# Attention of a gated block: transposes of P, o and x moved from TensorE to the DMA queue

### Which function is being tuned?

```python
x = x + tanh(g_xattn[0]) * xattn(layernorm(x), ctx, w_q, w_k, w_v, w_o)   # 16 heads of 32, softmax over 77 context rows
x = x + tanh(g_ffn[0]) * ffn(layernorm(x), W_fc, ln_w, ln_b, W_proj)
# xattn: q = x w_q^T, k = ctx w_k^T, v = ctx w_v^T, out = softmax(q k^T / sqrt(32)) v w_o^T
# ffn:   h = x tern(W_fc)^T; h = gelu(h); h = layernorm(h) * ln_w + ln_b; h tern(W_proj)^T
# tern(W) = sign(W) * min(round(|W| / mean|W|), 1)
```

### What was edited?

x is normalised by ScalarE (centred with a negated mean from GpSimd, then scaled), and split in SBUF. P is split in SBUF right after the exponential, o right after its division. The float16 halves are transposed by `dma_start_transpose` on SyncE's queue, four transfers for P, two for o and one for x in each pair. The values are weighed, and o projected, one pair later; each engine has a new order; the ternary weights are made in single steps between GpSimd's new work. In the listing the unrolled first and last pairs and the declarations are left out.

```diff
-            xt = sb(att, "xt", [P, 2, DB, 2 * P], f16)
+            xt = sb(att, "xt", [P, 2, 2, DB, P], f16)
...
-                pr = sb(run, "pr", [P, 2, NJ * P])
+                pr = sb(run, "pr", [P, 2, HS])
+                ph = sb(run, "ph", [P, 2, 2, NJ * P], f16)
+                xhl = sb(run, "xhl", [P, 2, 2, D], f16)
+                ohl = sb(run, "ohl", [P, 2, 2, D], f16)
...
+                        def turn_p(i, s, part):
+                            sp.wait_ge((ph_hi, ph_lo)[part], 2 * i + s + 1)
+                            if i and part == 0:
+                                sp.wait_ge(pv_prod, 2 * i + s - 1)
+                            sp.dma_start_transpose(pt[:, s, part].rearrange("p (j n) -> p j n", j=NJ), ph[:, s, part]).then_inc(p_turned[s], 16)
...
+                            sp.dma_start_transpose(ot[:, s].rearrange("p a k n -> p (a k) n"),
+                                                   ohl[:, s].rearrange("p a n -> p (a n)")).then_inc(o_turned[s], 16)
...
+                            sp.wait_ge(xh_lo, i - 1)
+                            sp.wait_ge(q_prod, 2 * i)
+                            sp.dma_start_transpose(xt[:].rearrange("p a s k n -> p (a s k) n"),
+                                                   xhl[:].rearrange("p a s n -> p (a s n)")).then_inc(x_turned, 16)
...
+                        for i in range(NP + 1):
+                            if i:
+                                turn_p(i - 1, 1, 1)
+                            if i + 4 < NP:
+                                sp.wait_ge(x_in, 16 * i + 32)
+                                load_x(i + 4)
+                            if 1 <= i < PW:
+                                load_sum(2 * i + 1)
+                            if i < NP:
+                                turn_p(i, 0, 0)
+                            if i:
+                                turn_o(i - 1, 0)
+                                turn_o(i - 1, 1)
+                            if i < PW - 1:
+                                load_sum(2 * i + 2)
+                            for c in range(2, NCHUNK):
+                                if NEXT_LOAD[c] == i:
+                                    load_chunk(c)
+                            if i < NP:
+                                turn_p(i, 0, 1)
+                            if i + 2 < NP:
+                                turn_x(i + 2)
+                            elif i < NP:
+                                turn_group(2 * (i + 2 - NP))
+                            if i < NP:
+                                turn_p(i, 1, 0)
...
                         def rstd(i):
                             pool.wait_ge(ve_ready, i + 1)
+                            pool.wait_ge(xn_made, 2 * (i - 2))
+                            g.tensor_tensor(nm[:], mv[:, :, 0], minus[:], ALU.mult).then_inc(nm_ready, 1)
                             g.tensor_tensor(rs[:], ve[:], neg_half[:, 0:2], ALU.pow).then_inc(rs_ready, 1)
...
+                        def x_low(i):
+                            pool.wait_ge(xh_hi, i - 1)
+                            g.tensor_tensor(xhl[:, 1].rearrange("p s n -> p (s n)"), xn[:].rearrange("p s n -> p (s n)"),
+                                            xhl[:, 0].rearrange("p s n -> p (s n)"), ALU.subtract).then_inc(xh_lo, 1)
...
+                        for i in range(NP):
+                            if 1 <= i < NP - 2:
+                                rstd(i + 2)
...
+                            if i > PW:
+                                ternarize_steps(i - 1, 1)
+                            if i < NP - 2:
+                                x_low(i + 2)
+                            else:
+                                group_low(2 * (i + 2 - NP))
+                            if i >= PW:
+                                ternarize_steps(i, 0)
...
+                        def turn(i, before=3, live=True, q_ahead=True, gammas=False):
+                            if live and before >= 1:
                                 pe.wait_ge(shifted, 2 * i)
                                 scores(i, 0, sc_ps)
...
+                                project_o(i - 2, 1)
+                            if before >= 1:
+                                weigh_v(i - 1, 0)
+                                if before >= 2:
+                                    pe.wait_ge(x_done, 2 * i - 3)
+                                weigh_v(i - 1, 1)
+                            if live:
+                                pe.wait_ge(shifted, 2 * i + 1)
+                                scores(i, 1, sc_ps)
+                            if q_ahead:
...
+                                project_q(0, Q_BANKS[0])
+                                project_q(1, Q_BANKS[1])
+                            if before >= 1:
+                                pe.wait_ge(normed, 2 * i)
...
+                                project_o(i - 1, 0)
...
+                        def turn(i, before=2, q_ahead=True, x_next=True, sums=False):
+                            if x_next:
+                                x_norm(i + 2, before == 0)
                             exp(i, 0)
+                            p_high(i, 0, before == 0)
+                            if before >= 1:
+                                o_high(i - 1, 0, before == 1)
+                                o_high(i - 1, 1, before == 1)
+                            if x_next:
+                                x_high(i + 2, before == 0)
+                            if sums:
+                                abs_sum(2 * i)
+                            exp(i, 1)
                             if q_ahead:
+                                q_high(i + 1, 0, Q_BANKS[0])
+                                q_high(i + 1, 1, Q_BANKS[1])
+                            if not x_next:
+                                group_high(2 * (i + 2 - NP))
+                            p_high(i, 1, before == 0)
...
+                        def p_low(i, s):
+                            dve.wait_ge(ph_hi, 2 * i + s + 1)
+                            v.scalar_tensor_tensor(ph[:, s, 1, 0:HS], pr[:, s, :], P_SCALE, ph[:, s, 0, 0:HS],
+                                                   ALU.mult, ALU.subtract).then_inc(ph_lo, 1)
...
+                            if before >= 1:
+                                p_low(i - 1, 1)
+                            if live:
+                                shift_scores(i, 0)
+                            if before >= 2:
+                                add_branch(i - 2, 0)
+                                add_branch(i - 2, 1)
+                            if before >= 1:
+                                norm_o(i - 1, 0)
+                                norm_o(i - 1, 1)
+                                o_low(i - 1, 0)
+                            if live:
+                                shift_scores(i, 1)
+                            if before >= 1:
+                                o_low(i - 1, 1)
...
+                                norm_x(i + 3)
+                            if live:
+                                p_low(i, 0)
...
+                                q_low(i + 1, 0, Q_BANKS[0])
+                                q_low(i + 1, 1, Q_BANKS[1])
```

More of the change, by code:

```diff
@@ L189, in transpose_x, with project_q @@
                 last.then_inc(xt_prod, 1)
-            def project_q(i, half, to, blocks=(0, 1)):
-                nc.tensor.wait_ge(xt_ready, 2 * i + 2)
-                for t in (2 * half + k for k in blocks):
+            def project_q(half, to):
+                for t in (2 * half, 2 * half + 1):
                     for n, (a, b) in enumerate(QKV_ORDER):
                         for k in range(DB):
-                            last = nc.tensor.matmul(to[:, (t % 2) * 2 * P:(t % 2 + 1) * 2 * P],
-                                                    wq[:, a, k, t * P:(t + 1) * P], xt[:, b, k, :],
+                            last = nc.tensor.matmul(to[:, (t % 2) * 2 * P:(t % 2 + 1) * 2 * P].rearrange("p (s n) -> p s n", s=2),
+                                                    wq[:, a, k, t * P:(t + 1) * P], xt[:, b, :, k, :],
                                                     start=(n == 0 and k == 0), stop=(n == 2 and k == DB - 1))
-                if 1 in blocks:
-                    last.then_inc(q_prod, 1)
+                last.then_inc(q_prod, 1)
             def scores(i, s, to):
@@ L535, in build @@
                 PW = 4
[L536 to L544, removed]
+                NEXT_LOAD = {c: PW + (3 * c - 4) // 4 + 1 for c in range(2, NCHUNK)}
+                wb = sb(run, "wb", [P, CW], f16)
                 PV_BANKS = ((V1, T0), (X0, V0))
@@ L547, in build @@
                     "p a (h c) -> p a h c", h=8) for n in (3, 6)]
[L548 to L557, removed]
+                O_BANKS = (X0, T1)
+                Q_BANKS = (V1, T0)
+                (maxd, shifted, expd, ph_hi, ph_lo, pad_zero, pv_prod, rcp, normed, oh_hi, oh_lo, o_prod, x_done,
+                 x_centred, xn_made, xh_hi, xh_lo, x_turned, g_turned,
```

(176 more changed lines are left out.)

241 lines of the change are left out of this document (56 added, 185 removed).

### What does the profiler show before the change?

The page is one execution under the profiler, slowest core; times in us unless marked ns, Lnnn a source line. Parts: engine busy times, 40 slices in busy tenths (PEclk is TensorE's granted clock), DMA queues, the critical chain, the costliest instruction groups (busy, mean ns, idle before and its releaser), DMA issues.

```text
span 857.7 us, 15796 instructions
## 1 busy us (share of the span) xinstructions
PE 824.9 (96%) x5872; PEld 503.7 (59%) x5872; DVE 722.9 (84%) x1058; ACT 413.2 (48%) x675; POOL 407.1 (47%) x304
## 2 busy tenths in 40 slices
PE   5889999999999999989999999999999999999996
PEld 4578777777777788644444544544544445445443
DVE  7798999999999989868949959779689598697795
ACT  2366554443333344445545455365365454553750
POOL 2320007988888800024626537347256365372471
PEclk9899999999999999999999999999999999999998
DMA  8056440112111000000000000000000000000001
GB/s 285 2 196 232 171 161 26 50 52 70 49 49 49 0 0 1 2 1 1 1 0 13 37 1 13 38 0 24 25 0 37 12 12 37 0 24 24 1 37 62
DMA packets 16545, 38.53 MB, mean 45 GB/s; under 512 B 1664, under 2 KB 2176, under 8 KB 16512
## 3 DMA queue, kind: packets, MB, share of 16 engines
q1 hardware_dynamic: 16512, 38.09, 12.5%
HBM read 29.69 MB, written 8.39 MB: 44 GB/s over the span
## 4 chain that ended last, share of the span: by engine, by line
PE 55%; DVE 0%; DMA 0%; DVEq 0%; issue 0%; SPq 0%
PE R L1096 26%; PE Z L1085 26%; PE SB L1110 2%; PE SB L1077 1%; PE XB L1077 1%; PE XB L1118 0%; DMA out<-ob 0%; DVE ob L1237 0%; PE SB L1125 0%; PE XB L1126 0%; DVE t L1223 0%; DVEq L1010 0%; DVE gr L1227 0%; SPq L1016 0%; DVEq L1236 0%
## 5 line engine op out<-in xcount | busy, mean ns | idle before, releaser
L1096 PE MATMUL R<-wt,gw 128*128 128x512 f16 x1024 | 236.7, 379 | 0.0
L1051 POOL TENSOR_TENSOR s<-s,sq 128x512 f32<-128x512 f32 x112 | 161.1, 1439 | 128.1 <-ACT sq L1174 128.0
L1163 ACT ACTIVATE gf<-Z 128x512 f32<-128x512 f32 x128 | 75.7, 591 | 213.7 <-PE Z L1085 213.7
L1096 PEld LDWEIGHTS R<-wt,gw 128*128 128x128 f16 x1024 | 100.1, 98 | 113.2 <-issue 0.8
L1200 DVE SCALAR_TENSOR_TENSOR gw<-gf,wsc,gw 128x512 f16<-128x512 f32 x128 | 124.1, 970 | 46.6 <-ACT gw L1169 46.5
L1208 DVE TENSOR_TENSOR s<-s,gf 128x512 f32<-128x512 f32 x112 | 144.9, 1294 | 0.6
L1085 PE MATMUL Z<-g_xt,wt 128*128 128x512 f16 x512 | 117.9, 379 | 1.1 <-PEq L562 1.1
L1085 PE MATMUL Z<-g_xt_odd,wt 128*128 128x512 f16 x512 | 117.7, 379 | 0.0
L1169 ACT ACTIVATE gw<-gf,wsc 128x512 f16<-128x512 f32 x128 | 92.4, 722 | 4.4
L681 PE MATMUL psum<-wo,ot 128*128 128x512 f16 x384 | 88.2, 379 | 5.8 <-DVE ot L852 5.8
L196 PE MATMUL psum<-xt,wq 128*128 128x256 f16 x768 | 91.4, 273 | 0.6 <-DVE pr L952 0.6
(11 more groups left out here) (148 smaller groups left out, 1121.9 us busy)
## 6 DMA issues: line engine op xcount, KB each, us to landing
xs<-x SPq DMA_DIRECT2D x16, 512.0 KB, 5.5
wt<-w_ffn SPq DMA_DIRECT2D x8, 1024.0 KB, 5.2
wc<-w_ffn SPq DMA_DIRECT2D x16, 512.0 KB, 3.2
out<-ob SPq DMA_DIRECT2D x32, 256.0 KB, 2.0
wt<-wk_t SPq DMA_DIRECT2D x1, 1024.0 KB, 6.4
wt<-wq_t SPq DMA_DIRECT2D x1, 1024.0 KB, 8.5
wt<-wv_t SPq DMA_DIRECT2D x1, 1024.0 KB, 11.5
wt<-wo_t SPq DMA_DIRECT2D x1, 1024.0 KB, 13.5
```

What stands on the lines that cost most here:

```text
L1051: g_.tensor_tensor(s12[:, 1], s12[:, 1], sq[:, h % 4], ALU.add).then_inc(s2_done, 1)
L1096: last = mm(R[tt][:, :], gw[:, a, h, tt * P:(tt + 1) * P], wpr[:, h, :], start=(h == 0 and a == 0), stop=(h == HB - 1 and a == 1))
L1163: a_.activation(gf[:, h % GR], Z[h % NZ][:, :], ACT.Gelu, scale=1.0 / X_SCALE).then_inc(gelu_done, 1)
```

### How long did it take before?

| | |
|---|---|
| time, median of 3 | 860.88 us (860.74 to 861.21) |
| profiled execution: time, span | 859.85 us, 857.7 us |
| PE busy | 824.9 us, 96% |
| DVE busy | 722.9 us, 84% |
| ACT busy | 413.2 us, 48% |
| POOL busy | 407.1 us, 47% |
| granted TensorE clock, mean | 0.989 of full speed |
| DMA queue of the core's transfers | 38.09 MB, 12.5% of 16 engines |

### What happened to the run time?

New time over old: 1.0515, so slower.

The changed kernel takes 904.66 us (903.48 to 905.12), 43.9 us more than the kernel before (860.81 us over its four executions); the ratio is 1.0515, with a 95% interval from 1.0502 to 1.0528. It is slower, and above the range that was predicted.

What follows compares the result with a forecast made beforehand. VectorE was to set the pace once TensorE, busy 79.97 of 80 us, lost its transposes. 861 us less 26 us for sixteen pairs at 18.4 us, plus 9 us drain, gave 844 us; predicted 845 us, range 822 to 890 us.

Steps and rivals of the forecast that it cites:

- TensorE freed of its transposes: Attention pairs: 36 float32 transposes leave TensorE, 4.8 us a pair; TensorE falls to about 15.2 us, the pair to 18.4 us.
- The queue left out of the sum: SyncE's queue, attention pairs: some 2.4 MB a pair in seven transfers, with no cost in the 844 us sum.
- the rival: Attention pairs: the queue needs 21.5 us a pair, adding 23 us; 893 us with drain; slower by over 0.2%: chance 0.37.
- The drain: End of attention: pipeline one pair deeper, last pair through three DMA transposes in a row; 9 us given back, without a row.
- GpSimd blocking VectorE: Attention pairs: VectorE operations reading two SBUF operands and busy GpSimd block each other, 2 to 3 us a pair.
- The period of before: Attention before the change: exponentials from 49.5 to 360.3 us counted as fifteen and a half pairs, about 20.05 us each.

### Why was the prediction wrong?

**The main cause.** The DMA transposes cost 54.8 us. With a plain DMA copy of the same bytes in the place of every transpose, all waits and orders kept, the kernel took 849.9 us, against 904.7 us with transposes and 860.7 us before. (That kernel leaves out the transposing itself, so its results are wrong; its bytes and the number of its instructions are the same.) Without the transposes' price the rest of the change is worth 11 us. In time lines from the traces (us, against the kernel before); the pairs run from the first exponential of the first pair to that of the last, 15 periods, and the drain from there to the feed-forward:

| part | all but the transposes | the transposes | sum |
|---|---|---|---|
| set-up | +1.1 | +1.9 | +3.0 |
| 15 pairs | -32.8 | +45.4 | +12.6 |
| drain | +19.4 | +10.3 | +29.8 |

The first column is the kernel with plain copies less that before (18.31 against 20.50 us a pair, drain 38.5 against 19.1 us); the second is the changed kernel (21.34 us, 48.8 us) less that with plain copies. The second sums to 57.6 us because the traced execution with plain copies was 2.7 us under its median. The set-up has no transpose in it, so its 1.9 us are not shown to be their price.

**TensorE freed of its transposes: right in size, in part by luck.** The prediction took 36 transposes, 4.8 us a pair, off TensorE, which would leave it 15.2 us, had VectorE set the pace and put a pair at 18.4 us, mutual blocking of VectorE and GpSimd included. With plain copies it measured 18.31 us, or 18.6 us without the first period, in which nothing is weighed yet. But TensorE was still busy 16.6 us a pair and VectorE 16.3 us: neither was full, and what sets these 18.6 us was not tested.

**The queue left out of the sum: the step that failed.** The sum that gave 844 us priced the queue at nothing: the transposes were to run beside the engines for free. The queue was named as the rival, at 21.5 us a pair and 893 us in all. A pair measured 21.34 us. The rival's mechanism was right and its total partly luck: a pair was 0.84 us over the true 20.50 us of before and not 1.45 us over 20.05, and the drain then took far more than the 9 us it had. The kernel before had no DMA transpose, so no row priced one, and the likeliest case should not have rested on its being free. What could be counted from the diff was 2.4 MB a pair, which the runs confirm (37.8 MB for sixteen pairs), in seven transfers behind one issuer. The rate was what was missing: from the busy time of the 16 DMA engines, less that of the kernel before, an estimated 178 GB/s for the transposes and 384 GB/s for the same bytes as plain copies. The Trainium skill, in "Advanced Engine Details and Errata", section "X-Bar Transpose (TRN2)", says that such transposes are as fast as regular DMAs. This case's traces disagree: the rate is less than half, and a transpose of P holds SyncE 1.52 us in place of 0.47 us.

How the 54.8 us divide is shown only roughly. One part is that SyncE is held while it issues. With plain copies and small transfers behind them, it was held 9.3 us a pair and the kernel took 862.6 us; held 13.6 us, it took 884.2 us. The transposes hold it 10.9 us; if the cost grows with the time held, and a small transfer behind a copy delays as a slow issue does, issuing has 13 to 34 us of the 54.8 us. The rest is put down to the slower movement by elimination: it was not run alone. With P alone copied plainly, 53% of the 54.8 us came back (875.6 us), near its 56% of the bytes. Some of the price comes by way of TensorE's clock: in the later pairs the granted clock was 0.92 with transposes (pairs 6 to 15) and 0.98 with plain copies (7 to 15), and TensorE was busy 17.4 against 16.6 us a pair.

**The drain: mis-sized.** The prediction gave 9 us back for a pipeline one pair deeper. The drain grew by 29.8 us. 19.4 us of it are there even with plain copies: the last pair's P and o go through two round trips of the queue, and TensorE has nothing else to do. (The first period gives back 4.5 of these: 14.2 us with plain copies, against 18.6 us for the others.) TensorE's clock falls as well: in the changed kernel the granted clock was 1.00 from 366 to 372 us, TensorE then worked 1.84 of 8 us, and from 400 to 413 us, where it worked 2.2 us, it was 0.50, the lower of the two levels of 1.2 and 2.4 GHz. The 24 products of the last projection of o took 7.27 us, where 12 took 2.75 us at full clock, so 24 would take about 5.5 us. The transposes' own share of the drain is a matter of the queue's order: with the eight transposes of the next stage's input behind those of P, the kernel took 890.6 us and the drain 37.4 in place of 48.8 us, which is no more than the 38.5 us of plain copies in the order as it was.

**GpSimd blocking VectorE: seen, and not on the path.** The low part of P took 1.43 us alone and 2.17 us beside a GpSimd operation. But with GpSimd's steps for the ternary weights cut to 8 columns the pairs from the sixth on did not get shorter (21.04 against 20.88 us), though ScalarE's long wait for GpSimd shrank; the kernel took 896.1 us, and its gain lay in the fifth pair, in which the thresholds of these weights are made, and in the set-up. This fifth pair took 20.3 us before, 23.6 us with plain copies and 27.3 us with transposes; why the new order makes it longer was not sought. With the loads for the sums behind the thresholds nearly empty the kernel took 895.0 us: beside them the transposes had filled the DMA engines in the first pairs (share 0.94), at 6.6 us for three pairs.

**The period of before.** The prediction counted fifteen and a half pairs from the first to the last exponential, as if the second exponential of a pair stood half a pair behind the first. In the last pair it stood 3.3 us behind, in the others 5.6 us or more. From first to first a pair takes 20.50 us, so the forecast pair of 18.4 us meant a gain of 2.1 us a pair and not the 1.65 us that was summed: an error of some 7 us that hid part of the others.

### What carries over to other kernels?

Work that leaves a full engine for the DMA queue must be priced there before it is called free: bytes by the transposes' own rate, and the time that the issuing engine is held, against the length of one turn. Run the kernel once with plain copies of the same bytes in their place; it tells in one run whether the transposing or the new order costs the time. In a queue in order, put last what nobody waits for, above all near the end, and count a deeper pipeline's drain by its round trips.

### What did the runs show of the hardware?

- A transpose of 128 x 1280 float16 values from SBUF to SBUF held SyncE 1.26 us at least (median 1.52 us) and landed 3.6 us after issue; a plain copy of the same 320 KB held it 0.47 us and landed after 2.9 us (medians).
- Four blocks of 128 columns held it 1.27 us (the transposes for the next stage, median), eight 1.23 us (o), sixteen 1.70 us at the least and 2.36 us in the median (x): the hold hardly follows the size up to ten blocks.
- The transposes went in small packets: 152,896 of under 512 bytes in the changed kernel, 7,648 with plain copies.
- The cost of a held SyncE was not even: with small transfers issued behind plain copies, the first 5.9 us more a pair cost this kernel 12.7 us, the next 4.3 us cost 21.6 us.
- With nothing else to do between two waits for the queue, TensorE's granted clock fell from 1.00 (366 to 372 us) to 0.50 (400 to 413 us).
